# Linear attention: the second normalisation applied by ScalarE as scale and shift, with a new order of operations on all engines

**Profiler page.** How to read it: one execution, slowest core, us unless ns; L and a number is a source line. 1 busy time by engine, 2 the same in 40 slices (tenths; PEclk the granted TensorE clock), 3 DMA queues, 4 the chain that set the end, 5 groups by cost and what they waited for, 6 DMA issues and landing times. The chain is left out here.

```text
span 2397.9 us, 41943 instructions
## 1 busy us (share of the span) xinstructions
PE 2076.3 (87%) x15601; PEld 1257.8 (52%) x15601; DVE 1674.4 (70%) x3952; ACT 1337.4 (56%) x2250; POOL 585.6 (24%) x458
## 2 busy tenths in 40 slices
PE   3999999998789999999997999999947588888756
PEld 2677777777544445454435777777734311111434
DVE  5677777776445556556546777777788799999577
ACT  2555555553344444545435666666633499999633
POOL 2333433342200010100003555555532100000321
PEclk8899999999889999999998999999978799999978
DMA  2000000000035533434431000000000321010000
GB/s 63 12 12 12 7 12 12 12 7 12 20 82 151 145 111 99 133 91 126 136 109 46 23 23 23 23 23 23 1 1 1 110 88 36 18 36 1 20 0 18
DMA packets 95740, 112.71 MB, mean 47 GB/s; under 512 B 30459, under 2 KB 69171, under 8 KB 95539
## 3 DMA queue, kind: packets, MB, share of 16 engines
q1 hardware_dynamic: 86323, 109.77, 16.0%
q10 hardware_dynamic: 9216, 0.27, 0.2%
HBM read 99.50 MB, written 10.49 MB: 46 GB/s over the span
## 5 line engine op out<-in xcount | busy, mean ns | idle before, releaser
L2826 DVE TENSOR_REDUCE qc_mx<-ps 128x1 f32<-128x1024 f32 x256 | 298.7, 1215 | 17.7 <-PE ps L2842 17.3
L2801 ACT ACTIVATE qc_E<-ps,qc_mx 128x1024 f32<-128x1024 f32 x256 | 284.7, 1114 | 28.1 <-DVE qc_mx L2826 28.0
L1247 DVE TENSOR_TENSOR mx_sg<-mx_sg,mx_us 128x512 f32<-128x512 f32 x192 | 134.3, 700 | 229.4 <-ACT mx_us L1633 229.2
L1629 ACT ACTIVATE mx_sg<-ps 128x512 f32<-128x512 f32 x192 | 114.6, 597 | 211.3 <-PE ps L1401 211.2
L2842 PE MATMUL ps<-qa_qs,qa_ks 64*128 64x512 bf16 x512 | 155.7, 392 | 53.9 <-ACT qc_E L2801 44.4
L1401 PE MATMUL ps<-mx_zT,mx_w 128*128 128x512 f32 x384 | 198.6, 599 | 2.9 <-DMA mx_w<-in_moe_w 2.9
L1414 PE MATMUL ps<-mx_sg,mx_w 128*128 128x512 f32 x384 | 195.7, 595 | 3.0 <-DMA mx_w<-in_moe_w 2.8
L1404 PE MATMUL ps<-mx_zT,mx_w 128*128 128x512 f32 x384 | 197.6, 596 | 0.0
L2842 PEld LDWEIGHTS ps<-qa_qs,qa_ks 64*128 64x128 bf16 x512 | 28.1, 95 | 226.7 <-ACT qc_E L2801 211.0
L2851 PE MATMUL ps<-qc_E,qc_vz 128*32 128x512 f32 x1024 | 140.7, 624 | 6.2 <-DVE qc_vz L2820 3.3
L1633 ACT ACTIVATE mx_us<-ps 128x512 f32<-128x512 f32 x192 | 114.6, 597 | 50.6 <-PE ps L1404 50.5
(11 more groups left out here) (424 smaller groups left out, 4650.9 us busy)
## 6 DMA issues: line engine op xcount, KB each, us to landing
mx_cb<-mx_rows SPq DMA_DIRECT2D x64, 384.0 KB, 3.6
mx_cb<-mx_rows SPq DMA_DIRECT2D x64, 256.0 KB, 3.9
mx_w<-in_moe_w SPq DMA_DIRECT2D x96, 128.0 KB, 2.1
mx_cb<-mx_rows SPq DMA_DIRECT2D x64, 128.0 KB, 3.9
mx_w<-in_moe_w SPq DMA_DIRECT2D x96, 64.0 KB, 3.5
gdn_Ab<-gdn_blocks SPq DMA_DIRECT2D x16, 256.0 KB, 3.2
la_W<-in_la_W SPq DMA_DIRECT2D x16, 256.0 KB, 3.0
qa_qs<-qk_rows SPq DMA_DIRECT2D x8, 512.0 KB, 4.1
```

The lines of the kernel that those rows point to most:

```text
L1247: e.tensor_tensor(sg[:, r, :], sg[:, r, :], us[:, r, :], ALU.mult).then_inc(s["au"], 1)
L1629: e.activation(sg[:, r, :], ps[:, 2 * m % 4, :], ACT.Silu).then_inc(s["silu"], 1)
L2801: e.activation(E[:, t % 3, h, :], slot(u), ACT.Exp, bias=mx[:, u % 8:u % 8 + 1], accum_out=zs[:, u % 8:u % 8 + 1]).then_inc(s["drained"], 1)
L2826: e.tensor_reduce(mx[:, u % 8:u % 8 + 1], slot(u), AX, ALU.max, negate=True).then_inc(s["mx"], 1)
```

**Old kernel.**

- time, median of three runs: 2401.54 us
- lowest run: 2395.58 us
- profiled execution, its own time: 2400.02 us
- its span in the trace: 2397.9 us
- PE busy over the span: 2076.3 us (87%)
- DVE busy: 1674.4 us (70%)
- ACT busy: 1337.4 us (56%)
- POOL busy: 585.6 us (24%)

**Task.**

```python
def layer(h, p):
    q = _phi((h @ wq + bq_).reshape(b, s, H, DH))      # _phi(t) = elu(t) + 1
    k = _phi((h @ wk + bk_).reshape(b, s, H, DH))
    v = (h @ wv + bv_).reshape(b, s, H, DH)
    kv = jnp.einsum('bshd,bshm->bhdm', k, v)
    z = 1.0 / (jnp.einsum('bshd,bhd->bsh', q, k.sum(axis=1)) + 1e-06)
    att = jnp.einsum('bshd,bhdm,bsh->bshm', q, kv, z).reshape(b, s, d)
    h = h + att @ wo + bo_
    h = _ln(h, g1_, be1_)                              # first normalisation
    y = jax.nn.gelu(h @ w1 + c1_, approximate=False) @ w2 + c2_
    return (_ln(h + y, g2_, be2_), None)               # second normalisation
```

**Modification.**

```diff
--- before.py
+++ after.py
@@ -2063,14 +2063,14 @@
     at = sb("at", [P, 2, GT, P])
     attT, h1T = sb("attT", [P, NT * P]), sb("h1T", [P, NT * P])
     hid = sb("hid", [P, 2, 4, 512])
-    nmrA = sb("nmrA", [P, NT])
+    nmrA, nmrB = sb("nmrA", [P, NT]), sb("nmrB", [P, NT])
     ln0 = layernorm_steps(c, st, "la0", c.x, z)
     lna = layernorm_steps(c, st, "laa", base, z)
     lnb = layernorm_steps(c, st, "lab", base, z)
     lnf = layernorm_steps(c, st, "laf", base, z)
     s = {n: c.sem("la_" + n) for n in (
         "wA0", "wA1", "wB0", "wB1", "wF", "ones", "xb", "sumA", "bq1", "bk1", "sumB", "tr", "hT", "g0", "base1", "q", "q1", "qe", "qf",
-        "kvp", "kv1", "ke", "kf", "s", "KV", "num", "den", "rec", "at", "tra", "att", "wo", "y1", "shA",
+        "kvp", "kv1", "ke", "kf", "s", "KV", "num", "den", "rec", "at", "tra", "att", "wo", "y1", "shA", "shB",
         "tr2", "h1T", "up", "act", "down", "g1", "base2", "y2", "f0", "f1", "f2", "f4")}
     ps = c.ps
     LAST = 2 * NL1
@@ -2190,16 +2190,16 @@
             ln_rstd(c, e, ln0, 0)
             ln_rstd(c, e, ln0, 1)
             for i in range(LAST + 3):
+                mlp_base(i - 3, 0)
+                mlp_base(i - 3, 1)
+                attention_base(i - 2, 0)
+                prepare_a(i)
+                mlp_rstd(i - 3, 0)
+                attention_rstd(i - 2, 0)
+                prepare_b(i - 2)
+                attention_base(i - 2, 1)
                 mlp_rstd(i - 3, 1)
                 attention_rstd(i - 2, 1)
-                mlp_base(i - 2, 0)
-                prepare_b(i - 1)
-                prepare_a(i)
-                mlp_base(i - 2, 1)
-                attention_base(i - 1, 0)
-                mlp_rstd(i - 2, 0)
-                attention_rstd(i - 1, 0)
-                attention_base(i - 1, 1)
                 if i == 0:
                     ln_rstd(c, e, ln0, 2)
                     ln_rstd(c, e, ln0, 3)
@@ -2306,10 +2306,10 @@
                     ln_apply(c, e, lnf, 0)
                     last_sum(0)
 
-            def mlp_norm(i, j):
+            def mlp_shift(i, j):
                 if live(i):
                     l, g, n = where(i, j)
-                    ln_apply(c, e, lnb, g, l)
+                    ln_shift(c, e, lnb, nmrB, s["shB"], g, l)
 
             def last_affine(g):
                 e.wait_ge(s["wF"], 16)
@@ -2332,35 +2332,35 @@
             ln_apply(c, e, ln0, 0)
             ln_apply(c, e, ln0, 1)
             for i in range(LAST + 2):
-                mlp_norm(i - 2, 0)
+                kv_bias(i - 1, 1, 1)
+                phi_k(i - 1, 0)
+                shift(i - 2, 1)
+                phi_k(i - 1, 1)
+                phi_q(i - 1, 0)
+                if i == 1:
+                    ln_stats(c, e, ln0, 2)
+                    ln_stats(c, e, ln0, 3)
+                mask_state(i - 1)
+                divide(i - 1, 0)
+                if i == 1:
+                    ln_apply(c, e, ln0, 2)
+                    ln_apply(c, e, ln0, 3)
+                phi_q(i - 1, 1)
+                mlp_sum(i - 2, 0)
+                mlp_stats(i - 2, 0)
+                mlp_shift(i - 2, 0)
+                divide(i - 1, 1)
                 attention_sum(i - 1, 0)
                 attention_stats(i - 1, 0)
                 shift(i - 1, 0)
                 mlp_sum(i - 2, 1)
                 mlp_stats(i - 2, 1)
+                attention_sum(i - 1, 1)
+                mlp_shift(i - 2, 1)
                 kv_bias(i, 0, 0)
-                mlp_norm(i - 2, 1)
-                attention_sum(i - 1, 1)
                 attention_stats(i - 1, 1)
                 kv_bias(i, 0, 1)
                 kv_bias(i, 1, 0)
-                kv_bias(i, 1, 1)
-                shift(i - 1, 1)
-                phi_k(i, 0)
-                phi_k(i, 1)
-                phi_q(i, 0)
-                if i == 0:
-                    ln_stats(c, e, ln0, 2)
-                    ln_stats(c, e, ln0, 3)
-                mask_state(i)
-                phi_q(i, 1)
-                divide(i, 0)
-                if i == 0:
-                    ln_apply(c, e, ln0, 2)
-                    ln_apply(c, e, ln0, 3)
-                mlp_sum(i - 1, 0)
-                mlp_stats(i - 1, 0)
-                divide(i, 1)
             last_affine(2)
             last_affine(3)
             ln_apply(c, e, lnf, 2)
@@ -2500,33 +2500,33 @@
 
             e.wait_ge(s["ones"], 1)
             for i in range(LAST + 2):
-                queries(i - 1, 1)
-                up(i - 2, 0, 3)
-                state(i - 1)
-                turn2(i - 2, 1)
-                attend(i - 1, 0)
-                down(i - 2, 0)
-                up(i - 2, 1, 0)
-                attend(i - 1, 1)
-                up(i - 2, 1, 1)
-                turn_att(i - 1, 0)
-                up(i - 2, 1, 2)
-                up(i - 2, 1, 3)
                 project(i - 1, 0)
                 turn(i, 0)
+                turn_att(i - 1, 1)
                 down(i - 2, 1)
-                turn_att(i - 1, 1)
                 queries(i, 0)
+                project(i - 1, 1)
                 keys_values(i, 0, 0)
                 turn2(i - 1, 0)
                 keys_values(i, 0, 1)
-                project(i - 1, 1)
                 up(i - 1, 0, 0)
+                up(i - 1, 0, 1)
                 turn(i, 1)
-                up(i - 1, 0, 1)
                 keys_values(i, 1, 0)
                 keys_values(i, 1, 1)
                 up(i - 1, 0, 2)
+                up(i - 1, 0, 3)
+                queries(i, 1)
+                state(i)
+                turn2(i - 1, 1)
+                attend(i, 0)
+                down(i - 1, 0)
+                up(i - 1, 1, 0)
+                turn_att(i, 0)
+                up(i - 1, 1, 1)
+                attend(i, 1)
+                up(i - 1, 1, 2)
+                up(i - 1, 1, 3)
 
         @block.scalar
         def _(e):
@@ -2571,6 +2571,11 @@
                 e.wait_ge(s["tra"], n + 1)
                 e.activation(attT[:, cols(g)], ps[:, 6 + j, :], ACT.Copy).then_inc(s["att"], 1)
 
+            def mlp_norm(i, j):
+                if live(i):
+                    l, g, n = where(i, j)
+                    ln_apply_act(c, e, lnb, nmrB, s["shB"], g, l)
+
             def norm(i, j):
                 if not live(i):
                     return
@@ -2596,28 +2601,30 @@
                     .then_inc(s["act"], 1)
 
             for i in range(LAST + 2):
-                norm(i - 2, 0)
-                query(i - 1, 0)
-                take_att(i - 2, 1)
-                take2(i - 2, 0)
-                gelu(i - 2, 0, 0)
-                take(i - 1, 1)
-                gelu(i - 2, 0, 1)
-                exp_query(i - 1, 0)
-                exp_key(i - 1, 0)
-                exp_key(i - 1, 1)
-                norm(i - 2, 1)
-                query(i - 1, 1)
-                gelu(i - 2, 0, 2)
-                gelu(i - 2, 0, 3)
-                exp_query(i - 1, 1)
-                take2(i - 2, 1)
-                gelu(i - 2, 1, 0)
-                gelu(i - 2, 1, 1)
-                take_att(i - 1, 0)
-                gelu(i - 2, 1, 2)
-                gelu(i - 2, 1, 3)
+                take_att(i - 1, 1)
                 take(i, 0)
+                norm(i - 1, 0)
+                query(i, 0)
+                take2(i - 1, 0)
+                mlp_norm(i - 2, 1)
+                gelu(i - 1, 0, 0)
+                take(i, 1)
+                gelu(i - 1, 0, 1)
+                exp_key(i, 0)
+                exp_query(i, 0)
+                exp_key(i, 1)
+                norm(i - 1, 1)
+                gelu(i - 1, 0, 2)
+                gelu(i - 1, 0, 3)
+                query(i, 1)
+                take2(i - 1, 1)
+                exp_query(i, 1)
+                gelu(i - 1, 1, 0)
+                take_att(i, 0)
+                gelu(i - 1, 1, 1)
+                mlp_norm(i - 1, 0)
+                gelu(i - 1, 1, 2)
+                gelu(i - 1, 1, 3)
 
 
 HB, DH = 16, 8
```

**After the run.** New time over old: 1.0043, so close to no change.

The changed kernel takes 2411.48 us (median of 7 runs) against 2400.45 us of the kernel before: ratio 1.0043, 95% interval 1.0027 to 1.0059, so 6 to 14 us slower. The profiled executions are 2405.75 and 2400.02 us, with spans of 2403.7 and 2397.9 us. Three executions of the changed kernel took 2405.0 to 2405.8 us and four 2411.5 to 2412.5 us; the trace is of one of the three, and one execution of the kernel before, at 4170.61 us, is left out of the ratio.

A forecast was written before the change was run, and what follows sets the result against it. TensorE was taken as the layer loop's limit, busy 28.60 of 30.13 us a pass. The longer chain about covered and the state perhaps 0.5 us sooner summed to minus 0.3 us, times 16: 2397 us, between 2372 and 2428.

The forecast's parts named there:

- minus 0.3 us a pass: Layer loop: all expected gains and losses together shorten each pass by 0.3 us, times 16 passes, minus 5 us.
- the new shift: VectorE, second normalisation: the added shift takes 0.1 to 0.3 us, because GpSimd stands still after each reciprocal root there.
- the strongest way to the other side: No matmul between second transpose and keys, GELUs queued behind normalisation: 1.5 us a pass more, 2425 us; over 2% slower, 0.05.
- The chain through ScalarE: From reciprocal root to next layer's transpose: shift 0.2 plus 1.64 instead of 1.11 us, 0.7 us longer, twice a pass.
- The cover: A transpose of the attention output and an up-projection, ordered ahead, cover about the 0.7 us longer chain, twice a pass.
- The state 0.5 us sooner: Layer loop: starting the first key exponential earlier lets the state matmuls begin perhaps 0.5 us sooner.
- ScalarE and VectorE's load: Per pass: ScalarE rises to 24.3 of 30.1 us, still not the limit; VectorE gains about 1.7 us nobody waits for.

**Why the prediction was wrong.**

It was forecast that the change would gain 5 us in 2401.54, to 2397 us. It lost: ratio 1.0043 (1.0027 to 1.0059), 2411.48 us. The time lay in the range of 2372 to 2428 us and within 2%, but on the other side; that it lay in the range is owed to the width of the range and not to the mechanism.

**The main cause.** TensorE's idle time grew from 1.71 to 2.17 us a pass (mean of 14 passes), where the sum had it fall by 0.3 us. The largest net part is a wait for GpSimd that the prediction had not counted. The attention matmuls of every pass wait for a mask step of VectorE (L2264, 128x16), and this step waits for GpSimd: in both kernels, in every pass but the first, it ends 0.03 to 0.04 us after GpSimd's addition. In the changed kernel ScalarE's application of the first normalisation ends later against the state matmuls (0.76 us or more after their start, 0.17 us in every other pass before), GpSimd's multiply and addition start when it ends, and the addition now stands across the mask step in every pass but the first: 18.4 us for the 16 mask steps instead of 14.5. In the trace this is 3.6 us of the 7.9 us by which the phase of the linear attention grew. Written as a tensor_tensor that reads the column from PSUM, the step takes 0.17 us with GpSimd running beside it; the changed kernel then takes 2389.55 us and the kernel before 2388.1 us with the same edit, and their distance falls from 0.43% to 0.13%. The trace with the edit shows the whole growth of this wait gone. By the times that is about 70% of the loss, by the trace 45%; the intervals of the times allow both.

**The step that failed** is the sum "minus 0.3 us a pass", by two terms that it put at nothing. The first is that wait, 0.26 us a pass. The prediction had it in its hand: it read from the trace that a shift of 4 elements takes 1.22 us because it ends with a GpSimd multiply, and took 0.1 to 0.3 us for the new shift, which stands where GpSimd is idle. That was right, 0.163 us. But it looked only at the instruction that the change adds. It did not ask which other small VectorE steps on the path stand beside GpSimd, and where GpSimd's operations go when the application that releases them moves. The second is the missing matmul between the second transpose and the keys that need its copy. The prediction named it as the strongest way to the other side, with 1.5 us a pass together with the GELUs behind the normalisation, and left it out of the sum. TensorE's wait there grew from 0.24 to 0.98 us, by 0.74 us a pass. This is read from the traces; no run puts a matmul back there.

**The chain through ScalarE.** It was said to be 0.7 us longer, from 0.2 plus 1.64 instead of 1.11 us, and covered by matmuls that now stand ahead. The sizes were right (0.163 and 52.5 us over 32 groups, or 1.64). The cover came true too, but it was not free. With only the applications moved to ScalarE in the old order the kernel took 2405.49 us, and TensorE waited 0.43 us a pass for the GELUs behind the application; in the changed kernel that wait is nothing. With the new order alone, VectorE still applying, it took 2405.3 us, and the stretch from attention to the next state was 27.27 us in the usual pass, as in the changed kernel, against 26.85 to 27.34 before. The order has the wait of 0.98 us at the keys whoever applies. Putting one GELU back ahead of a copy, the place where an up-projection visibly waits, gave nothing (2411.21 us): the wait at the keys stayed at 0.98 us.

**The state 0.5 us sooner** came true: from the start of the second group's keys to the state matmuls a pass takes 4.49 us, 5.14 us before in the mean, and TensorE's wait before the state fell from 0.49 us to nothing. The first key exponential starts 1.79 us after these keys instead of 2.43, as was meant; VectorE's old shift, which stands on the same way, also fell, from 0.93 to 0.16 us in the passes compared, and the two are not told apart by a run. The gain was spent before that, at the keys, which start later by their longer wait. How 0.5 us became 0.3 in the sum was not said.

**The end of the phase** was not in the sum. With the last GELUs behind the application TensorE paused 3.68 us before the last down-projection instead of 0.84, and the end grew by 2.2 us. With only the applications moved it grew as well (61.8 against 58.8 us), with the order alone it did not (58.5). The granted clock over the 32 matmuls behind the pause was 0.69, but the kernel before has a like stretch of 3.4 us at 0.50 one down-projection earlier, so the clock explains little of the difference.

**ScalarE and VectorE's load** were as forecast: 23.94 us of ScalarE a pass, forecast as 24.3, still not the limit, and 2.1 us less of VectorE, forecast as 1.7. Of the other side that the prediction named, at 1.5 us a pass, the missing matmul cost about half of that (0.74 us) and was for the most part paid back by the earlier state; for the GELUs behind the normalisation TensorE waited nowhere inside the loop of the changed kernel.

The Trainium skill, in "SBUF — State Buffer", section "Who interferes with whom", says that VectorE and GpSimd share one pair of ports as an exclusive lock: a tensor_scalar that runs in a two-port mode, or an instruction with two SBUF inputs beside a GpSimd operation that reads SBUF, waits for the whole of the other's instruction, an instruction with at most one SBUF input outside those modes does not, and the order of issue decides who waits. The traces agree for the most part: the tensor_scalar waits (1.18 us beside GpSimd's addition), the shift with two SBUF inputs waits (1.23 us against 0.16), and the tensor_tensor with one input in PSUM does not (0.17 us). In which mode the tensor_scalar runs no run shows. On the order they agree only roughly: the step took 0.23 us where its record begins 0.16 us before the addition's, but 1.30 us or more in four passes where it begins 0.01 to 0.03 us before. And beside the running reciprocal root of GpSimd it was not held (0.23 us).

**What to carry to other kernels.**

When an operation is moved, list the small VectorE steps on the limiting engine's path that stand beside GpSimd operations, and what releases those operations: a step of 16 elements can cost more than a microsecond a pass, and its price changes with work that seems to have nothing to do with it. A VectorE step that ends at the same moment as a GpSimd operation, pass after pass, is probably waiting, however long its row says it runs; a tensor_tensor form with one input in PSUM took that wait away here, for about 12 us in the kernel before and 20 us in the changed one by their times, 9.4 and 12.8 us inside the phase. A weak place that a prediction names belongs in its sum with a price: a transpose with nothing between it and the matmuls that need its copy cost 0.74 us a pass here. A new order that covers a longer chain has a price of its own, so time the order and the move apart before both are kept.

**What the runs showed that was not expected.**

- The mask step as tensor_scalar, with 16 elements a partition, takes 0.23 to 1.32 us; as tensor_tensor with the column from PSUM 0.17 us in all 16 passes. The kernel before gained 0.52% by that one line, more than the change itself moved.
- The two halves of the change cost about 6 us each and together 10 us, in different stretches: the order alone 6.9 us between attention and state, the whole change 3.2 us there and 3.6 us at the mask step.
- Both kernels have a stretch of 3.4 us near the end of the phase in which the granted clock is at its lower level (1.2 GHz), at different places: before it lies behind a pause of TensorE of 3.21 us, after behind one of 3.68 us. With the new order alone such a stretch came behind pauses of 1.20 and 0.98 us.
